# A row scatter by indirect DMA with 128 row numbers a write instead of 125, and other shares of it in each stage

### Which function is being tuned?

```python
# L0, and twice in L1: aggregate h[src] * weight (or norm) over dst
msgs = h[src] * edge_weight[:, None]
agg = segment_sum(msgs, dst, N)
...
# L2: an MLP for each edge
edge_input = concat([x[src], edge_attr_32])
messages = gelu(edge_input @ mW1 + mb1) @ mW2 + mb2
gates = sigmoid(gelu(edge_input @ gW1 + gb1) @ gW2 + gb2)
aggregated = segment_sum(messages * gates, dst, N)
...
# L3: a product for each edge
msg = gelu(x @ W_pre + b_pre)[src] * edge_attr_96
aggr = segment_sum(msg, dst, N)
```

### What was edited?

The indirect write takes all 128 partitions of the stage and of `rows_i`. The row numbers of partitions 125 to 127 are set once by an iota: each of these 3 x 800 rows has a place of its own behind the others in `slots`, which is never read. `slots` grows by those rows. The shares of the scatter in the stages are 188, 40, 65, 35, 65, 48 and 359 tiles instead of 170, 36, 58, 32, 60, 44 and 400.

```diff
-    slots = nc.dram_tensor("slots", (SLOT_ROWS + PN * T, ROW), F32, kind="Internal").ap()
+    slots = nc.dram_tensor("slots", (SLOT_ROWS + P * T, ROW), F32, kind="Internal").ap()
...
                     link(nc.gpsimd.memset(aggT[:], 0.0))
+                    link(nc.gpsimd.iota(rows_i[:], [[1, T]], base=SLOT_ROWS, channel_multiplier=T))
...
                 pool.indirect_dma_start(
-                    slots, bass.IndirectOffsetOnAxis(ap=rows_i[0:TILE, j:j + 1], axis=0),
-                    row_stage[s % 2][0:TILE, k, :], None).then_inc(scatter.scattered[s], 16)
+                    slots, bass.IndirectOffsetOnAxis(ap=rows_i[:, j:j + 1], axis=0),
+                    row_stage[s % 2][:, k, :], None).then_inc(scatter.scattered[s], 16)
...
-        UNTIL = (170, 206, 264, 296, 356, 400)
+        UNTIL = (188, 228, 293, 328, 393, 441)
```

More of the change, by code:

```diff
@@ L98, in program @@
     assert (T - PART_FIRST[NPARTS - 1]) * C2 <= BANK and D["edge_rows"].shape == (P, T, ROW)
-    assert 2 * GROUP_MOST * C2 * 2 <= C * 2 * F * 4 and PART_TILES * TILE < OWN and SLOT_ROWS + PN * T < 1 << 24
+    assert 2 * GROUP_MOST * C2 * 2 <= C * 2 * F * 4 and PART_TILES * TILE < OWN and SLOT_ROWS + P * T < 1 << 24
     ROOT_F = math.sqrt(F)
```

### What did one profiled run look like?

The page is one execution under the profiler, slowest core; times in us unless marked ns, Lnnn a source line. Parts: engine busy times, 40 slices in busy tenths (PEclk is TensorE's granted clock), DMA queues, the critical chain, the costliest instruction groups (busy, mean ns, idle before and its releaser), DMA issues. The chain is left out here.

```text
span 2206.9 us, 50936 instructions
## 1 busy us (share of the span) xinstructions
PE 1736.8 (79%) x18502; PEld 1572.7 (71%) x18502; DVE 1534.3 (70%) x3762; ACT 807.4 (37%) x1694; POOL 1258.2 (57%) x996
## 2 busy tenths in 40 slices
PE   0699999998369349532999999999555947999996
PEld 0588888887368249431888888888544647999995
DVE  7888979886613523361888888888544557999992
ACT  1577777775200010031666666666322420000001
POOL 2228888885877577586888888888886100000000
PEclk9999999999579569765999999999777857999996
DMA  2658787785468449125999999898655107999990
GB/s 64 266 203 303 259 286 273 265 285 185 166 217 294 162 139 365 43 79 165 265 274 268 267 273 266 261 271 270 174 170 146 44 0 278 383 381 375 371 342 25
DMA packets 193035, 503.36 MB, mean 228 GB/s; under 512 B 67731, under 2 KB 71731, under 8 KB 181386
## 3 DMA queue, kind: packets, MB, share of 16 engines
q1 hardware_dynamic: 114084, 329.77, 44.6%
q0 software_dynamic: 70768, 106.18, 16.1%
q10 hardware_dynamic: 7920, 64.00, 7.7%
HBM read 341.59 MB, written 157.38 MB: 226 GB/s over the span
## 5 line engine op out<-in xcount | busy, mean ns | idle before, releaser
L1034 POOL DMA_INDIRECT slots<-row_stage,rows_i x800 | 1152.9, 1441 | 272.4 <-issue 227.0
L1988 ACT ACTIVATE m_both<-ps,unpower 128x1536 f32<-128x1536 f32 x147 | 226.6, 1541 | 82.1 <-PE ps L1919 82.1
L1932 PE MATMUL ps<-t,m_both 128*97 128x80 f32 x2350 | 243.1, 258 | 2.3 <-DVE t L2043 2.3
L1265 PE MATMUL ps<-hot_cd,hot_src 125*128 125x300 f16 (+2 forms) x800 | 221.6, 277 | 16.2 <-DVE hot_low L1132 14.6
L2134 PE MATMUL ps<-p_hot,p_msg 128*96 128x80 f32 x2350 | 228.6, 250 | 4.2 <-DVE p_msg L2171 3.8
L1932 PEld LDWEIGHTS ps<-t,m_both 128*97 128x97 f32 x2350 | 221.2, 171 | 12.1 <-DVE t L2043 2.4
L1394 PE MATMUL ps<-step_blocks,store 125*96 125x200 f16 x2000 | 180.3, 251 | 59.8 <-PEq L314 48.8
L1919 PE MATMUL ps<-store,m_sel 125*128 125x192 f16 x2350 | 223.0, 249 | 0.0
L1394 PEld LDWEIGHTS ps<-step_blocks,store 125*96 125x96 f16 x2000 | 177.6, 123 | 62.8 <-issue 62.8
L1267 PE MATMUL ps<-hot_cd,hot_high 125*128 125x300 f16 (+2 forms) x800 | 221.0, 276 | 0.0
L1269 PE MATMUL ps<-hot_cd,hot_low 125*128 125x300 f16 (+2 forms) x800 | 221.0, 276 | 0.0
(11 more groups left out here) (271 smaller groups left out, 2783.3 us busy)
## 6 DMA issues: line engine op xcount, KB each, us to landing
slots<-clear SPq DMA_DIRECT2D x147, 520.0 KB, 5.8
pairs<-slots SPq DMA_DIRECT2D x108, 520.0 KB, 6.6
row_stage<-in_edge_rows POOLq DMA_DIRECT2D x46, 1105.0 KB
m_rows<-slots SPq DMA_DIRECT2D x93, 520.0 KB
p_rows<-slots SPq DMA_DIRECT2D x93, 520.0 KB, 6.4
m_src<-src_rows SPq DMA_DIRECT2D x147, 256.0 KB
p_src<-src_rows SPq DMA_DIRECT2D x147, 256.0 KB
step_blocks<-blocks ACTq DMA_DIRECT2D x30, 1250.0 KB, 8.7
```

The lines of the kernel that those rows point to most:

```text
L1034: pool.indirect_dma_start(slots, bass.IndirectOffsetOnAxis(ap=rows_i[0:TILE, j:j + 1], axis=0), row_stage[s % 2][0:TILE, k, :], None).then ...
L1265: pe.matmul(window(bank), hot_src[r][:, k, :], cells, start=(k == COVER[0]), stop=(k == COVER[-1]))
L1932: mm = pe.matmul(ps[0:F1, SCATTER_BANK + s % 2, 0:WIN_PART], both[i % 3][:, k, 0, :], hot[i % 3][:, k, :], start=(c == 0), stop=(c == C - 1))
L1988: nc.scalar.activation(both[i % 3][:].rearrange("p (q g) b f -> p q (g b) f", g=2)[:, :, :, 0:F], ps[:, 0:Q, 0:4 * F].rearrange("p q (g f) ...
```

### What were the times without the change?

| | |
|---|---|
| median of 3 runs | 2202.53 us (2200.47 to 2210.4) |
| the profiled execution | 2208.53 us, span 2206.9 us |
| busy: PE, PEld, DVE | 79%, 71%, 70% |
| busy: POOL, ACT | 57%, 37% |
| indirect writes (L1034) | 800, 1152.9 us busy, mean 1441 ns |
| indirect writes, first and last start | 150.9 and 1699.9 us |
| mean granted TensorE clock | 0.887 |

### Faster or slower?

The kernel now needs 5.0% less time.

The kernel with 128 row numbers and the new shares takes 2093.44 us (median; 2090.39 to 2096.33), against 2201.5 us before. The ratio is 0.9501, with a 95% interval of 0.9471 to 0.9532: 5.0% faster.

What follows compares the result with a forecast made beforehand. The prediction took the scatter on GpSimd to bound the third layer's message pass: 2202 - 80 = 2122 us, with cheaper tiles paying for the 41 moved ones and three more rows costing little; predicted 2125 us, range 2095 to 2168.

Steps and rivals of the forecast that it cites:

- starved by the scatter: MLP pass of the third layer: scattered tiles run out from about 1545 us, TensorE half busy; without this 80 us less.
- The moved tiles: 41 of the MLP pass's 400 tiles go to earlier stages; the remaining 359 end near 1635 us, pass 80 us shorter.
- An even deal of the rows: Indirect writes on GpSimd: 128 rows over 16 engines, 125 over 5; takes away waiting, about 10% of time per tile.
- waiting within the issue: Indirect writes over the whole trace: mean 1.44 us against 1.19 with little DMA traffic, 0.25 us x 800 looks like waiting.
- nothing is gained ahead of the MLP pass: Stages before the MLP pass: about 10% less time per tile pays for the 41 tiles put there.
- Three more rows cost little: Each scattered tile: three more rows, 2.4%, cost little.
- The strongest way to slower: Issue on GpSimd dearer with 128 rows: 1.75 us instead of 1.44, 800 tiles 250 us more, about 2370 us; slower 0.07.

### Why the direction held, and which step failed

The main cause of the measured outcome: with 128 row numbers instead of 125 the issue of an indirect write takes GpSimd 0.97 us instead of 1.19 in quiet stretches, and 1.18 instead of 1.44 on the whole. The number of rows alone decides that. With 126, 127 and 128 row numbers, and the same shares, the quiet issue took 0.987, 2.55 and 0.97 us. With 128 row numbers and the old shares the kernel took 2085.6 us (ratio to before 0.9458, 0.9433 to 0.9484), so beside the cheaper issue the moved tiles give nothing: with the new shares it took 2093.4 us (0.9501, 0.9471 to 0.9532). With 125 row numbers and the new shares it took 2162.9 us (0.9814, 0.9795 to 0.9834).

The packets show what the number of rows changes. This is one write of 520 B rows, as the sizes in the traces' DMA records have it:

| row numbers | packets with rows | small packets | last ones | in all | so: engines with rows, rows on each | quiet issue |
|---|---|---|---|---|---|---|
| 125 | 15 of 4160 B, 5 of 520 B | 33 of 32 B, 11 of 4 B | 16 of 4 B | 80 | 5, 25 | 1.19 us |
| 126 | 14 of 4160 B, 14 of 520 B | 2 of 32 B, 2 of 4 B | 16 of 4 B | 48 | 14, 9 | 0.987 us |
| 127 | 15 of 4160 B, 1 of 3640 B | 225 of 32 B, 15 of 28 B | 16 of 4 B | 272 | 1, 127 | 2.55 us |
| 128 | 16 of 4160 B | none | 16 of 4 B | 32 | 16, 8 | 0.97 us |

The rows go in pieces of 8, and for each piece every engine without rows has a small packet in its place, of 4 B for each row of the piece. The records do not name the engines; their number is read from these counts. The Trainium skill (DMA: Bandwidth & Descriptors, "Why a DMA increments its semaphore by 16 and not by 1") states that the largest number of engines up to 16 that divides the rows is taken; the traces agree, with counts that fit 5, 14, 1 and 16 engines for 125, 126, 127 and 128 rows.

Point by point:

- The MLP pass of layer 2 was starved by the scatter from about 1545 us, and without that it would be 80 us shorter: right. It became 88 us shorter (733.0 to 644.8 us) at the same 72 lots in 300 us, and TensorE stood at the full clock until the end.
- The moved tiles were put down as what frees the pass: only half right. With 125 row numbers they shorten it by 63 us, not 80, and TensorE still lacks rows at its end (busy 43.84 of 50 us from 1600 to 1650 us). They are not needed when a tile gets cheaper: with 128 row numbers and the old shares the 400 tiles left for the pass were scattered by 1544 us, and TensorE was busy for 49.41 of the 50 us before 1550.
- An even deal of the rows makes a tile cheaper, by 10%, as it takes away waiting within the issue: right in kind, wrong in where and in size. This is the step that failed. The prediction took the difference between the mean and the quiet 1.19 us for waiting, and let the deal take away some of it, just enough to pay for the moved tiles. What fell was the quiet time itself, by 0.22 us; of the 0.26 us by which the mean fell, only 0.04 is waiting (mean less quiet time: 0.25 before, 0.21 after). A tile's cost fell by 15%, from 1.74 to 1.48 us. Nor does the waiting go with DMA traffic: between 640 and 700 us before, with the DMA engines' share at 1.00, 37 writes took 1.19 us each, as one did at a share of 0.18 from 1000 to 1010 us. The mean was 1.84 us in the first stage, at shares of about 0.8 and with VectorE busy some 85% of the time (31% from 640 to 700 us). What the writes wait for there was not tested.
- So nothing is gained ahead of the MLP pass, as the cheaper tile just pays for the 41 moved ones: wrong, and this is most of the miss. The pass began at 991.2 us instead of 1018.7, although 41 tiles more were done by then. The 27.5 us, with 8 more from the pass, turn the predicted 2125 us into some 2090.
- Three more rows cost little: right. They add 3 x 800 x 520 B = 1.25 MB (written to DRAM: 158.62 MB instead of 157.38), and the pass has the same rate with them.
- The strongest way to slower, an issue of 1.75 us or more on GpSimd, did not happen with 128 rows. It is real, though: with 127 row numbers it came, and the kernel took 3832 us.

Where the 27.5 us ahead of the pass lie is read from the first write of each stage. The first line is its time, the others are lengths, from a stage's first write to the next one's, in us:

| | before | 128, new shares | 128, old shares | 125, new shares |
|---|---|---|---|---|
| first write of `l0_tail` | 559.1 | 555.7 | 556.9 | 572.2 |
| `l0_tail` | 69.3 | 66.8 | 60.9 | 74.7 |
| `block_pass`, first | 112.8 | 109.2 | 109.6 | 111.0 |
| `l1_middle` | 65.4 | 60.9 | 58.0 | 70.7 |
| `block_pass`, second | 128.6 | 124.3 | 124.7 | 128.4 |
| `l1_tail_all` | 84.5 | 75.1 | 72.9 | 84.8 |

The change saves 3 us in the first stage, 8 us in the two passes, whose last write ends 19 us and more ahead of the next stage's first (why they got shorter stays open), and 16 us in the three short tails, which end on GpSimd. About 11 of these 16 us are the writes: from the first start to the last end they take 64.4, 60.5 and 74.0 us before and 62.0, 56.5 and 69.5 us after, though there are 4, 3 and 4 more of them. The other 5 lie behind the last write of `l1_tail_all`, and they go with the shares and not with the row numbers. Before, a load of the next part stands right behind that write, and the next block begins 9.6 us after the write's end; after, there is no load, and it is 4.9 us:

```profile
1009.13 0.61 POOL L1019 DMA_DIRECT2D row_stage<-in_edge_rows  x1
1018.75 0.19 POOL L1876 MEMSET m_both<- 128x8 f32 x3 [9.01 <-POOLq L314]
...
985.36 0.95 POOL L1035 DMA_INDIRECT slots<-row_stage,rows_i  x1 [0.30 <-issue]
991.18 0.20 POOL L1877 MEMSET m_both<- 128x8 f32 x3 [4.86 <-POOLq L314]
```

With 128 row numbers and the old shares it is 8.2 us, again behind a load; with 125 and the new shares 4.2 us, without one. That the block's end waits for this load is the likely reason, but was not tested by itself.

After the fact, the quiet times fit the rows that one engine gets: 1, 17 and 119 rows more than with 128 (for 126, 125 and 127) go with 0.017, 0.22 and 1.58 us more, so 17, 13 and 13 ns for each. As every engine without rows has 4 B in the place of each row, a write holds 16 entries, rows or stand-ins, for each row of one engine's share; that GpSimd's time goes by these entries is an inference. The fit by the small packets is looser (4, 44 and 240 of them, 4 to 7 ns each), and the estimate made ahead, 0.075 us for each round, gave 1.04 us for 126 rows and 2.1 for 127 and missed. Both fits were made from the numbers that they explain and not tested on others.

### What carries over to other kernels?

Where GpSimd issues many small indirect writes and its pace holds a stage, choose the number of rows so that they divide over many engines, even if some rows are idle ones to a place of their own. Here 3 idle rows in 128 (16 engines with 8 rows each) made the kernel 5% faster, 1 idle row in 126 (14 with 9) nearly as much (2098.8 us, one run), and 127 made it 1.7 times as long. The packet counts by size on the page before are a sign of an uneven deal, before anything is tried: 4,000 packets of 512 B to 2 KB are five single rows in each of 800 writes, which are gone with 128. When work on a pacing engine gets cheaper, look at the stages that end on that engine alone too, and time the shares of work again: here the ones tuned to the old cost were as good as the new ones. Look also at what stands last in a stage whose end waits for all engines, as a load of the next part does here: some 5 us seem to hang on it.

### What was not expected of the hardware?

The cost of an indirect write on GpSimd is not monotonic in the rows: 1.19 us for 125, 0.987 for 126, 2.55 for 127 and 0.97 for 128. In the MLP pass, under a DMA share of 0.92 to 0.94, the mean issue fell from 1.374 to 1.032 us, by more than the quiet time did (0.22), so there the waiting within the issue fell as well, from 0.18 to 0.06 us; in the first stage it stayed (0.65 and 0.64 us, from a mean of 1.835 us before and 1.607 after, for 170 and 188 tiles). The engines that get no rows of a write still have packets of it: with 127 row numbers only 16 of the 272 packets of a write carry rows, and 240 small ones stand in for rows on the other engines.
